# Residual sums, a norm and memsets taken off GpSimd at the start of five stages of a two-layer decoder

## What was changed

In both feed-forward stages the sums X + XX + bias move from GpSimd to VectorE, behind its 16 norms; GpSimd waits until they are done. Then it builds the picking table in a scratch tile instead of in VA (first stage only) and clears the last six batches of VA with their ones, for the cross stage that follows. That stage clears only the first two batches, and its other memsets wait for the second group of norms. In the memory read GpSimd's memsets wait for the first group of norms and its additions for all four, and ScalarE copies the router keys after its first transposed group instead of before. In the causal stage the residual's norm is formed by ScalarE, one tile at a time in its last loop, from a shift that VectorE computes.

```diff
--- before.py
+++ after.py
@@ -151,8 +151,6 @@
         BM = sb("BM", [P, P])
         PICK = sb("PICK", [P, 16 * P], F32R)
         PICKS = PICK[:, :].rearrange("p (k a g m) -> p k a g m", k=2, a=2, g=4)
-        blank = VA[:, 4096:4096 + 16 * P]
-        blanks = blank.rearrange("p (k a g m) -> p k a g m", k=2, a=2, g=4)
 
         CONST = 5
 
@@ -453,12 +451,28 @@
                             output(g - 1)
 
 
+        KTILE = S // P
+        VBALL = VA[:, :].rearrange("p (b t h c) -> p b t h c", b=B, t=KTILE, h=H)
+
+        def values_cleared(pool, batches, done):
+
+            for n, b in enumerate(batches):
+                pool.memset(VBALL[:, b], 0.0).then_inc(done, 1)
+            pool.wait_ge(done, len(batches))
+            for b in batches:
+                for jj in range(2):
+                    v = VBALL[:, b].rearrange("p t (x j c) e -> p (t x) j c e", j=2, c=4)
+                    pool.memset(v[:, :, jj, :, 16 * jj + DH:16 * jj + DH + 1], 1.0).then_inc(done, 1)
+
         def feed_forward(cx, L, func, eps, stats):
             cut, at = arena(cx, SCRATCH)
             hn = [cut(G) for _ in range(NG)]
             hT = [cut(G) for _ in range(2)]
             res = [cut(G) for _ in range(NG)]
             hid = [cut(HC * G) for _ in range(2)]
+            if L == 0:
+                blank = cut(16 * P)
+                blanks = blank.rearrange("p (k a g m) -> p k a g m", k=2, a=2, g=4)
             n_ = lambda s: sem(f"f{L}_" + s)
             order = [1, 2, 3, 0]
             OUT = 3
@@ -469,6 +483,13 @@
                     norm_stats_dve(dve, f"f{L}", stats, eps)
                     for g in range(NG):
                         normed(dve, g, XX, hn[g], RS, n_("hn"))
+                    for g in range(NG):
+                        s_ = slice(g * G, (g + 1) * G)
+                        dve.tensor_tensor(res[g], X[:, s_], XX[:, s_], ALU.add).then_inc(n_("sum"), 1)
+                    for g in range(NG):
+                        dve.wait_ge(n_("sum"), g + 1)
+                        dve.tensor_tensor(tiles(res[g]), tiles(res[g]), over(row(f"fc2b_{L}"), GT), ALU.add)\
+                            .then_inc(n_("res"), 1)
                     for g in range(NG):
                         if L == 0 and g == NG - 1:
                             dve.wait_ge(sem("picks_ready"), 32)
@@ -483,12 +504,7 @@
 
                 @block.gpsimd
                 def _(pool):
-                    for g in range(NG):
-                        s_ = slice(g * G, (g + 1) * G)
-                        pool.tensor_tensor(res[g], X[:, s_], XX[:, s_], ALU.add).then_inc(n_("sum"), 1)
-                        pool.wait_ge(n_("sum"), g + 1)
-                        pool.tensor_tensor(tiles(res[g]), tiles(res[g]), over(row(f"fc2b_{L}"), GT), ALU.add)\
-                            .then_inc(n_("res"), 1)
+                    pool.wait_ge(n_("res"), NG)
                     if L == 0:
                         pool.memset(blank, 0.0).then_inc(sem("blank_filled"), 1)
                         pool.wait_ge(sem("blank_filled"), 1)
@@ -499,6 +515,8 @@
                                     of = ident[:, :].rearrange("p (i d g) -> p i d g", i=4, g=4)[:, :, :, g]
                                     for c in ((0, 1), (2, 3), (0, 2), (1, 3))[2 * k + a]:
                                         pool.tensor_copy(to[:, :, c, :], of).then_inc(sem("picks_ready"), 1)
+                    values_cleared(pool, range(2, B), sem(f"v{L}_filled"))
+                    pool.wait_ge(sem(f"v{L}_filled"), (B - 2) * 3)
 
                 @block.scalar
                 def _(act):
@@ -574,11 +592,9 @@
 
 
 
-        KTILE = S // P
         LEAD = 23
         OF_ACT = (1, 0, 1, 1, 0, 1, 1, 0)
         NH = B * H
-        VBALL = VA[:, :].rearrange("p (b t h c) -> p b t h c", b=B, t=KTILE, h=H)
 
         def cross(cx, L, stats):
             causal = L == 0
@@ -640,8 +655,8 @@
                 @block.gpsimd
                 def _(pool):
                     zero, table = n_("zeroed"), n_("table")
-                    for b in range(B):
-                        pool.memset(VBALL[:, b], 0.0).then_inc(zero, 1)
+                    values_cleared(pool, range(2), n_("ones"))
+                    pool.wait_ge(n_("hn"), 2)
                     for t_ in (KX, MX, EX):
                         pool.memset(t_, 0.0).then_inc(zero, 1)
                     pool.memset(below, 1.0).then_inc(zero, 1)
@@ -650,13 +665,7 @@
                     else:
                         pool.iota(gapi, pattern=[[-1, P]], base=0, channel_multiplier=1).then_inc(n_("iota"), 1)
                         pool.iota(posi, pattern=[[P, 2]], base=0, channel_multiplier=1).then_inc(n_("iota"), 1)
-                    pool.wait_ge(zero, B)
-                    for b in range(B):
-                        for jj in range(2):
-                            v = VBALL[:, b].rearrange("p t (x j c) e -> p (t x) j c e", j=2, c=4)
-                            pool.memset(v[:, :, jj, :, 16 * jj + DH:16 * jj + DH + 1], 1.0)\
-                                .then_inc(n_("ones"), 1)
-                    pool.wait_ge(zero, B + (5 if causal else 4))
+                    pool.wait_ge(zero, 5 if causal else 4)
                     for g in range(4):
                         pool.memset(KX5[:, g, :, :, 2 * g:2 * g + 2], -1.0).then_inc(table, 1)
                     pool.affine_select(out=below, in_=below, compare_op=ALU.is_ge, fill=0.0, base=-1,
@@ -753,7 +762,7 @@
                     normed(dve, 1, X, hn[1], RS, n_("hn"))
                     for g in range(NG):
                         dve.wait_ge(n_("vp"), g + 1)
-                        dve.wait_ge(n_("ones"), 4 * g + 4)
+                        dve.wait_ge(n_("ones"), 6)
                         low(g, 1)
                         for x4 in range(2):
                             for jj in range(2):
@@ -1307,6 +1316,7 @@
 
                 @block.gpsimd
                 def _(pool):
+                    pool.wait_ge(n_("hs"), 1)
                     pool.memset(front_w, 0.0).then_inc(n_("front_clear"), 1)
                     pool.memset(rk[0:MASK + 1], 0.0).then_inc(n_("cleared"), 1)
                     pool.memset(rq[0:MASK + 1], 0.0).then_inc(n_("cleared"), 1)
@@ -1314,7 +1324,7 @@
                     pool.memset(rq[MASK:MASK + 1], 1.0).then_inc(n_("cleared"), 1)
                     pool.wait_ge(n_("cleared"), 3)
                     for g in range(NG):
-                        pool.wait_ge(n_("hs"), g + 1)
+                        pool.wait_ge(n_("hs"), NG)
                         s_ = slice(g * G, (g + 1) * G)
                         pool.tensor_tensor(X[:, s_], X[:, s_], hs[:, s_], ALU.add).then_inc(n_("xh"), 1)
                     pool.wait_ge(n_("gate"), 1)
@@ -1339,11 +1349,7 @@
                     norm_stats_act(act, "m")
                     act.wait_ge(n_("var"), 1)
                     act.activation(lv, var, ACT.Ln, bias=1.0).then_inc(n_("lv"), 1)
-                    act.wait_ge(n_("cleared"), 3)
-                    act.activation(rk[MASK:MASK + 1], row("mask")[MASK:MASK + 1], ACT.Copy)
                     act.wait_ge(n_("rkp"), 1)
-                    act.activation(rk[0:RD], PS[0:RD, 7, :], ACT.Copy).then_inc(n_("rk"), 1)
-
                     act.wait_ge(n_("front_clear"), 1)
                     act.activation(front_w[:, UP:UP + UNC], w("unc1"), ACT.Copy)
                     act.activation(front_w[:, 0:RD], PS[:, 6, 0:RD], ACT.Copy).then_inc(n_("front_w"), 1)
@@ -1353,6 +1359,9 @@
                         act.activation(hT[g % 2], front(g, 0), ACT.Copy).then_inc(n_("hT"), 1)
 
                     transposed(0)
+                    act.wait_ge(n_("cleared"), 3)
+                    act.activation(rk[MASK:MASK + 1], row("mask")[MASK:MASK + 1], ACT.Copy)
+                    act.activation(rk[0:RD], PS[0:RD, 7, :], ACT.Copy).then_inc(n_("rk"), 1)
                     for g in range(NG):
                         if g + 1 < NG:
                             transposed(g + 1)
@@ -1482,6 +1491,7 @@
             rec = [cut(H) for _ in range(2)]
             att = [cut(D) for _ in range(3)]
             aT = [cut(D) for _ in range(2)]
+            shift = cut(NT)
             n_ = lambda s: sem("a1_" + s)
 
 
@@ -1501,6 +1511,8 @@
                     norm_stats_dve(dve, "a1", stats, 1e-5, 1e-6)
                     normed(dve, 0, X, hn[0], RS2, n_("hn"))
                     normed(dve, 1, X, hn[1], RS2, n_("hn"))
+                    dve.scalar_tensor_tensor(out=shift, in0=MV[:, :, 0], scalar=-1.0, in1=RS[:, :], op0=ALU.mult,
+                                             op1=ALU.mult).then_inc(n_("shift"), 1)
                     dve.memset(va[:, :, :, DH:EH], 1.0).then_inc(n_("ones"), 1)
                     for g in range(NG):
                         for k in range(g * GT, (g + 1) * GT):
@@ -1511,7 +1523,7 @@
                             normed(dve, g + 2, X, hn[g % 2], RS2, n_("hn"))
                     def residual(k):
```

(8 more changed lines are left out.)

## The computation

```python
# layer 0
h = ln(x); y = h + linear_attention(ln(h)) @ proj + b      # elu(q)+1, elu(k)+1, 16 heads of 8
x = x + y + gelu(ln(y) @ fc1) @ fc2 + b                    # hidden 512
h = ln(x); x = x + causal_softmax_attention(h, ctx)        # 16 heads of 8, keys and values from ctx
h = ln(x); x = x + h + gate(h) * top8_memory_read(h)       # 512 memory slots
# layer 1
h = ln(x); y = h + performer_causal(ln(h)) @ wo            # relu features, prefix sums
x = x + y + gelu(ln(y) @ fc1) @ fc2 + b
h = ln(x); x = x + softmax_attention(h, ctx, time_decay)
h = ln(x); x = x + top8_of_64_experts(h) + shared(h)
```

## Where the time went without the edit

| | |
|---|---|
| time, median of 3 runs | 1069.84 us (1065.16 to 1708.79) |
| time of the profiled execution | 1062.83 us |
| its span | 1061.1 us |
| PE / DVE / ACT / POOL busy | 85% / 53% / 38% / 15% |
| POOL L488 + L490, residual sums, each feed-forward | 8 instructions of 1.26 us |
| POOL L644, VA cleared, each cross stage | 7.81 us from 109.90 and from 556.77 |
| POOL L248, norm of the causal stage | 12.90 us from 407.80 |

### Profiler output for the unedited kernel

The page is one execution under the profiler, slowest core; times in us unless marked ns, Lnnn a source line. Parts: engine busy times, 40 slices in busy tenths (PEclk is TensorE's granted clock), DMA queues, the critical chain, the costliest instruction groups (busy, mean ns, idle before and its releaser), DMA issues. The chain is left out here.

```text
span 1061.1 us, 19234 instructions
## 1 busy us (share of the span) xinstructions
PE 898.2 (85%) x7596; PEld 515.3 (49%) x7596; DVE 560.8 (53%) x1402; ACT 401.2 (38%) x719; POOL 160.1 (15%) x330
## 2 busy tenths in 40 slices
PE   4739699999996984778487699999988699999998
PEld 3527455555553663444275456555545233333343
DVE  4562645455535495699626556666517243334433
ACT  2324342444444662100234406555544233333333
POOL 4360310000003116343304020100100000000000
PEclk9959899999997698899698899999998899999999
DMA  4000100000000000000001000000000877777774
GB/s 177 1 0 2 40 1 1 2 2 1 2 2 1 1 1 1 0 1 0 1 1 40 1 2 3 3 3 4 2 2 16 183 167 173 161 171 176 172 166 103
DMA packets 19593, 47.32 MB, mean 45 GB/s; under 512 B 2609, under 2 KB 12849, under 8 KB 15409
## 3 DMA queue, kind: packets, MB, share of 16 engines
q1 hardware_dynamic: 19504, 46.10, 18.0%
HBM read 44.52 MB, written 1.57 MB: 43 GB/s over the span
## 5 line engine op out<-in xcount | busy, mean ns | idle before, releaser
L1079 DVE TENSOR_REDUCE AR<-PS 128x3 f32<-128x384 f32 (+1 forms) x256 | 160.0, 625 | 135.3 <-PE PS L949 73.1
L1166 ACT ACTIVATE AR<-PS 128x384 f32<-128x384 f32 (+1 forms) x256 | 139.2, 545 | 146.5 <-PE PS L949 79.9
L1748 DVE TENSOR_TENSOR AR<-AR 128x512 f32<-128x512 f32 x128 | 88.5, 692 | 148.2 <-ACT AR L1771 135.4
L1785 PE MATMUL PS<-AR 128*128 128x512 f32 x256 | 135.3, 610 | 10.4 <-DVE AR L1748 10.4
L1771 ACT ACTIVATE AR<-PS 128x512 f32<-128x512 f32 x128 | 76.4, 597 | 156.7 <-PE PS L1828 156.6
L1828 PE MATMUL PS<-AR 128*128 128x512 f32 x256 | 131.5, 596 | 0.0
L933 PE MATMUL PS<-KS,QS 32*128 32x256 f32 (+1 forms) x512 | 126.5, 326 | 0.0
L913 PE MATMUL PS<-QS,KS 32*128 32x256 f32 (+1 forms) x512 | 119.9, 313 | 4.6 <-ACT AR L1166 3.1
L924 PE MATMUL PS<-MT,SEL 32*128 32x256 f32 (+1 forms) x512 | 120.1, 314 | 0.0
L913 PEld LDWEIGHTS PS<-QS,KS 32*128 32x128 f32 x512 | 74.9, 183 | 69.1 <-issue 38.0
L1785 PEld LDWEIGHTS PS<-AR 128*128 128x128 f32 x256 | 40.4, 190 | 84.7 <-DVE AR L1748 83.5
(11 more groups left out here) (275 smaller groups left out, 1487.5 us busy)
## 6 DMA issues: line engine op xcount, KB each, us to landing
AR<-gates SPq DMA_DIRECT2D x64, 512.0 KB, 6.3
AR<-in_ctxT SPq DMA_DIRECT2D x8, 256.0 KB, 3.1
AR<-in_wup SPq DMA_DIRECT2D x32, 64.0 KB, 1.8
AR<-in_wdown SPq DMA_DIRECT2D x32, 64.0 KB, 2.0
W<-in_wts SPq DMA_DIRECT2D x2, 768.0 KB, 8.8
X<-in_x SPq DMA_DIRECT2D x4, 256.0 KB, 4.0
out_x<-AR SPq DMA_DIRECT2D x4, 256.0 KB, 2.2
RO<-in_rows SPq DMA_DIRECT2D x1, 738.0 KB, 6.3
```

The source lines that it names most:

```text
L1079: dve.tensor_reduce(M[b % 2][:, :, pos_], PS[:, a % 3, 0:NCOL].rearrange("p (x c) -> p x c", x=NBLK), AX_X, ALU.max).then_inc(n_("max"), 1)
L1166: act.activation(PT[:, h % 8, 0:NCOL], PS[:, 3 + slot(h) % 3, 0:NCOL], ACT.Exp)\
L1748: dve.tensor_tensor(hw[c % 2], chunk(CB[k % 3], c), si[c % 2], ALU.mult)\
L1785: pe.matmul(acc(c), lhs, hw[c % 2][0:rows_], start=False, stop=True, skip_group_check=True)\
```

## Expected

TensorE waits for VectorE at the start of five stages; 8.0 + 6.5 + 2.4 + 3.1 + 1 = 21 us should reach the end, from about 1066 to 1045 us, range 1035 to 1057.

## Measured

The kernel now needs 2.7% less time.

| | before | after |
|---|---|---|
| time, median of 4 executions | 1067.5 us (1063.7 to 1069.84, and one of 1708.79); 1065.16 us of the other three | 1036.62 us (1035.1 to 1038.22) |
| ratio after / before | | 0.9732, 95% interval 0.9697 to 0.9766 |
| profiled execution, its span | 1062.83, 1061.1 us | 1038.22, 1036.4 us |
| PE / DVE / ACT / POOL busy | 85 / 53 / 38 / 15% | 87 / 53 / 39 / 12% |

The ratio is that of 1036.62 to 1065.16 us and stands for 28.5 us (0.0268 x 1065.16), with an interval of 24.9 to 32.3 us. Thirteen later executions of the kernel before, taken beside the experiments, have a median of 1064.15 us (1061.62 to 1071.9).

A forecast was written before the change was run, and what follows sets the result against it.

The forecast's parts named there:

- Feed-forward stages: Start of both feed-forward stages: norms without GpSimd's additions beside them let the first Gelu start 8.0 and 6.5 us earlier.
- Cross stages: Start of both cross stages: VectorE's first remainder stops waiting for norms and ones; value projections end the wait, 2.4 and 3.1 us.
- Causal stage: Causal stage: GpSimd's products begin about 5 us sooner, but the third group of norms is held up instead; 1 us gained.
- Memory stage: Memory stage: first norms come earlier, but ScalarE waits for later memsets before its second copy; nothing gained.
- The way to the other side: VectorE's additions and memsets delay each front as before; causal third norm group and memory-stage ScalarE lose 8 us: 1072 us.

## Afterwards

### Why the prediction was right, and where it was short

The forecast was 1045 us, 21 us faster, and the kernel took 1036.6 us, 28.5 us faster by the ratio of 0.9732. The main cause is the one that was named: VectorE's norms no longer share their time with GpSimd's additions and memsets. In the traces the stages gained 27.4 us, 6.4 us more than their terms: 2.6 in the cross stages, where TensorE's clock was left out, 2.0 in the causal stage, 1.1 in the memory read and 0.7 in the feed-forward. With the feed-forward sums put back on GpSimd beside the norms, the kernel took 1051.0 us, and the two stages went from 38.3 and 39.0 us to 47.4 and 46.0; with the same sums on GpSimd but begun after the norms, the stages took 37.8 and 39.1 us. So it isn't GpSimd's slower addition (1.26 us against VectorE's 0.62) that the change removed, it is the overlap. That last kernel's whole time does not settle it (two executions of 1036 and 1038 us, two of 1050); its stages do.

**Feed-forward stages: 8.0 and 6.5 us forecast, 8.6 and 6.6 measured in the stages.** Each step came as forecast. Sixteen norms took 12.26 us beside GpSimd's additions and take 4.19 us alone (4.45 forecast); the first Gelu starts 7.4 us after the stage's first aggregate instead of 15.5 and 13.9, which is 8.1 and 6.5 us sooner; VectorE's own eight additions end 6 us before the first output, which waits for TensorE. Putting the sums back beside the norms gave up 9.1 and 7.0 us.

**Cross stages: 2.4 and 3.1 us forecast, 3.7 and 4.5 measured; this term was mis-sized.** The step was that VectorE's first remainder (a projection in PSUM less its rounded part, which the stacking products then take) would stop waiting for norms and memsets and wait for the value projections alone. It held: the remainder comes 2.4 and 3.3 us earlier. The second wait was 3.3 us by the forecast's own rows too (567.10 less 563.8), not 3.1. What was left out is TensorE's clock behind the wait. TensorE had been idle for 2.44 us in the first stage and 3.23 in the second before the first eight stacking products, which then took 3.09 and 3.68 us; after the change it is idle for 0.38 us and not at all, and they take 2.13 and 2.14 us. While most of them ran, the granted clock was 0.50 of 2.4 GHz before the change, which is the lower level of 1.2 GHz, and is 1.00 after it. With the clearing put back into the cross stages alone, the remainder was late again, the products took 3.56 and 3.75 us, and the kernel took 1044.8 us: 8.2 us for what the forecast had at 5.5.

**Causal stage: 1 us forecast, 1.85 measured.** The forecast saw that the outer products would start sooner and hold up the third group of norms in place of the fourth. They did: the third takes 6.77 us and the fourth 1.10, where before it was 1.11 and 8.62. The third group was held for less than the fourth had been, since only 6.7 of the 8.6 us of products were left when it began. With GpSimd's norm put back the stage took 104.4 us against 102.6; the whole, one execution of 1035.9 us, does not show so small a part. The stage was 3.0 us longer before the change; 1.2 us of that did not come back with the norm and are not explained.

**Memory stage: nothing forecast, 1.1 us shorter in the traces.** ScalarE does wait 2.82 us for the moved memsets, as foreseen. The same stage took 68.8 to 71.5 us in the other runs, in which nothing in it was altered, so 1.1 us is less than can be told here; that part was not undone alone.

The parts that were put back give 9.1 + 7.0 + 8.3 + 1.85 = 26.2 us in their stages, inside the interval of 24.9 to 32.3 us. The way to the other side that the forecast named, 1072 us because VectorE's own additions and the later memsets hold it up as long as before, did not come: the additions end before they are needed, the causal stage's third group of norms lost 5.7 us where the fourth gained 7.5, and the memory stage, with ScalarE's new wait in it, is not longer.

What holds VectorE up shows in its single norms. Three groups of them (number of norms, then shortest, median and longest in ns): the first feed-forward stage before the change, the causal stage's fourth group before it and its third group after it:

```profile
L248 DVE TENSOR_SCALAR AR<-VA,MV,RS x16: 328/530/3160, 65.2 to 77.1; 128x128 f32<-128x128 f32 x16
...
L248 DVE TENSOR_SCALAR AR<-X,MV,RS x4: 333/334/7853, 421.5 to 429.7; 128x128 f32<-128x128 f32 x4
...
L246 DVE TENSOR_SCALAR AR<-X,MV,RS x4: 382/2206/2208, 404.7 to 409.2; 128x128 f32<-128x128 f32 x4
```

In the feed-forward stage the first eight norms took 0.7 to 3.2 us each, until GpSimd's additions of 1.26 us and the memset behind them had ended, and the other eight 0.33 us each. Beside GpSimd's products of 2.14 us three of the third group's norms took 2.21 us each, one to a product; but the fourth group's first norm took 7.85 us, until all four products had ended, and the three behind it 0.33 us. So a norm waits for whole instructions of GpSimd, sometimes for several; what decides for how many is not shown. The Trainium skill has such a wait in "SBUF — State Buffer", section "SBUF: two separate sides": a VectorE operation in a mode that uses two ports shares one pair of them with GpSimd under an exclusive lock, and whichever comes second blocks for the other's whole instruction. The traces agree for GpSimd's additions, products and memsets, though no run shows in which mode the norms ran or that a lock is the cause. They don't agree for GpSimd's own norms: beside its TENSOR_SCALAR (16 in 12.80 us) VectorE's eight norms took 2.25 us, against 2.14 us when GpSimd was still. For that operation the measurement decides.

### What to carry to other kernels

When VectorE's short operations on SBUF take several times their usual length, look at what GpSimd runs at the same time: put the two in different stretches before asking which engine is better for the work, since the same additions on GpSimd cost their stages nothing once they ran behind the norms. Where VectorE's front is what TensorE waits for, count the TensorE instructions just behind the wait as well, because they ran at a lower granted clock after it: here 1.0 to 1.5 us on top of a wait of 2.4 to 3.3 us. And read a small part in the stage that it is in: the causal norm's 1.85 us showed in the stage (104.4 against 102.6 us) and not in the whole (1035.9 against 1036.6 us).

### What the runs showed of the hardware that was not expected

GpSimd's operations are not alike as neighbours. Beside its TENSOR_SCALAR of 0.80 us VectorE's norms went on at 0.28 us each (eight in 2.25 us), and beside its COPYs of 128x32 eight norms took 0.33 us each, no longer than the 0.34 us beside an idle GpSimd; beside its additions of 1.26 us and a memset of 1.81 us eight norms took 0.7 to 3.2 us each. VectorE's operations that read PSUM were not held by GpSimd's products: the 16 TENSOR_SCALAR of 128x256 out of PSUM in the causal stage, three of them beside these products, took 0.42 to 0.43 us each.
